# Ranks and list products interleaved chunk by chunk in the first gather stage

## The edit

The loop over blocks, with groups of four chunks of ranks put in, becomes a loop over the 196 chunks. For each chunk TensorE takes the rank products of that chunk and then its share of the list, three or four pairs (the share is even over the chunks, and a block of 8 pairs is cut where a share ends). VectorE makes the rank one-hot of the chunk four further on, then the one-hot block of the list if one starts in this share, then reads the rank. The products, one-hots and reads are as many as before, and each is the same; only the order on TensorE and VectorE differs.

```diff
--- before.py
+++ after.py
@@ -276,14 +276,14 @@
         self.nc.tensor.matmul(self.ps[0][:, 0:T], self.k.ident[:, :], self.so.base[:, self.d, :], start=True, stop=True)
         self.nc.tensor.matmul(self.ps[1][:, 0:T], self.k.ident[:, :], self.start[:, :], start=True, stop=True)
 
-    def one_hot(self, dve, g, s):
-        for i in range(4):
+    def one_hot(self, dve, g, s, only=range(4)):
+        for i in only:
             if past(g, 4):
                 dve.wait_ge(self.passed, 4 * g + i - 15)
             self.nc.vector.tensor_scalar(self.oh[:, 4 * s + i, :], self.so.iota16[:, 0:T], self.so.tile[:, self.d, bass.ds(chunk(g, i), 1)], None, ALU.is_equal).then_inc(self.hot, 1)
 
-    def prefix(self, t, g, s):
-        for i in range(4):
+    def prefix(self, t, g, s, only=range(4)):
+        for i in only:
             n = 4 * g + i
             slot = 4 * s + i
             t.wait_ge(self.hot, n + 1)
@@ -293,8 +293,8 @@
                 t.wait_ge(self.ranked, n)
                 self.nc.tensor.matmul(self.ps[1 - i % 2][:, 0:T], self.so.upto[:, :], self.oh[:, (slot - 1) % 16, :], start=False, stop=True, skip_group_check=True).then_inc(self.passed, 1)
 
-    def read(self, dve, g, s):
-        for i in range(4):
+    def read(self, dve, g, s, only=range(4)):
+        for i in only:
             n = 4 * g + i
             dve.wait_ge(self.prefixed, n + 1)
             if past(g, 1):
@@ -726,19 +726,20 @@
     def within(self, value, top):
         return self.nc.s_assert_within(value, 0, top, skip_runtime_bounds_check_because="clamped where the list is made")
 
-    def add(self, t, d, n, msg, list_of):
+    def add(self, t, d, n, msg, list_of, some=range(8)):
 
         hot = d * HOTS + n
-        if n % (STEP // 8) == 0:
-            i = n // (STEP // 8)
-            why = "places and chunks are clamped where the list is made"
-            words = 2 * STEP + 2 * (i % 2 == 0)
-            _, self.at = self.nc.values_load_multi_w_load_instructions(list_of[0:1, WORDS * i:WORDS * i + words], engines=[t.engine], min_val=0, max_val=msg.shape[1], skip_runtime_bounds_check_because=why)
-            if i % 2 == 0:
-                t.wait_ge(self.arrived, self.at[2 * STEP] & 127)
-                t.wait_ge(self.free, self.at[2 * STEP + 1] & 127)
-        t.wait_ge(self.hot, hot + 1)
-        for q in range(8):
+        if some[0] == 0:
+            if n % (STEP // 8) == 0:
+                i = n // (STEP // 8)
+                why = "places and chunks are clamped where the list is made"
+                words = 2 * STEP + 2 * (i % 2 == 0)
+                _, self.at = self.nc.values_load_multi_w_load_instructions(list_of[0:1, WORDS * i:WORDS * i + words], engines=[t.engine], min_val=0, max_val=msg.shape[1], skip_runtime_bounds_check_because=why)
+                if i % 2 == 0:
+                    t.wait_ge(self.arrived, self.at[2 * STEP] & 127)
+                    t.wait_ge(self.free, self.at[2 * STEP + 1] & 127)
+            t.wait_ge(self.hot, hot + 1)
+        for q in some:
             if 8 * n + q < PAIRS:
                 place = self.within(self.at[8 * n % STEP + q], (8 * BANKS - 1) * D)
                 chunk = self.within(self.at[STEP + 8 * n % STEP + q], msg.shape[1] - msg.shape[1] // C)
@@ -784,7 +785,8 @@
         emptied = s.sem("emptied")
         stored = [s.sem(f"stored{u}") for u in range(4)]
         rows_of = own.rearrange("p c w -> p (c w)")
-        ranks_at = [n * HOTS // CG for n in range(CG)]
+        upto = [c * 8 * HOTS // C for c in range(C + 1)]
+        steps_at = [[(n, range(max(a - 8 * n, 0), min(b - 8 * n, 8))) for n in range(a // 8, (b + 7) // 8)] for a, b in zip(upto, upto[1:])]
         with nc.Block() as block:
 
             @block.gpsimd
@@ -801,11 +803,10 @@
             def _(t):
                 pr.clear(t)
                 rk.begin(t)
-                for n in range(HOTS):
-                    for r in range(CG):
-                        if ranks_at[r] == n:
-                            rk.prefix(t, r, r % 4)
-                    pr.add(t, 0, n, rows_of, so.first_list)
+                for c in range(C):
+                    rk.prefix(t, c // 4, c // 4 % 4, [c % 4])
+                    for n, some in steps_at[c]:
+                        pr.add(t, 0, n, rows_of, so.first_list, some)
 
             @block.vector
             def _(dve):
@@ -813,14 +814,13 @@
                 rk.second_start(dve)
                 pr.match(dve, 0, 0)
                 rk.one_hot(dve, 0, 0)
-                for n in range(HOTS):
-                    if n + 1 < HOTS:
-                        pr.match(dve, 0, n + 1)
-                    for r in range(CG):
-                        if ranks_at[r] == n:
-                            if r + 1 < CG:
-                                rk.one_hot(dve, r + 1, (r + 1) % 4)
-                            rk.read(dve, r, r % 4)
+                for c in range(C):
+                    if c + 4 < C:
+                        rk.one_hot(dve, (c + 4) // 4, (c + 4) // 4 % 4, [c % 4])
+                    for n, some in steps_at[c]:
+                        if some[0] == 0 and n + 1 < HOTS:
+                            pr.match(dve, 0, n + 1)
+                    rk.read(dve, c // 4, c // 4 % 4, [c % 4])
                 rk.spots(dve)
 
             @block.scalar
```

## The computation

```python
msg = node_feats[src] + edge_feats
agg_sum = jax.ops.segment_sum(msg, dst, num_segments=N)
deg = jax.ops.segment_sum(jnp.ones((src.shape[0],), dtype=node_feats.dtype), dst, num_segments=N)
agg_mean = agg_sum / jnp.maximum(deg, 1.0)[:, None]
h = (1.0 + eps[0]) * node_feats + agg_mean
h = jax.nn.relu(_batchnorm(h @ W1 + b1, gamma1, beta1))
h = jax.nn.relu(_batchnorm(h @ W2 + b2, gamma2, beta2))
```

## The kernel as it stood

| | |
|---|---|
| time, median of 3 runs | 3878.38 us (3875.73 to 3881.05) |
| profiled execution: time, span | 3883.04 us, 3881.2 us |
| mean granted TensorE clock, whole span | 0.733 |
| first gather stage: first gather to start of last list product | 678.9 to 1154.8 us |
| TensorE matmuls busy, span / GpSimd / VectorE | 79% / 55% / 63% |

### Its profile

How to read it: one execution, slowest core, us unless ns; L and a number is a source line. 1 busy time by engine, 2 the same in 40 slices (tenths; PEclk the granted TensorE clock), 3 DMA queues, 4 the chain that set the end, 5 groups by cost and what they waited for, 6 DMA issues and landing times. The chain is left out here.

```text
span 3881.2 us, 57099 instructions
## 1 busy us (share of the span) xinstructions
PE 3065.8 (79%) x14649; PEld 2287.0 (59%) x14649; DVE 2447.8 (63%) x5072; ACT 1175.5 (30%) x3754; POOL 2123.2 (55%) x1771
## 2 busy tenths in 40 slices
PE   6660332788879989978578998978998997899888
PEld 1110000455554443266468888868888886888887
DVE  9980996555543336678635855862783784487376
ACT  0000220122222214366423443323343332334333
POOL 1000774888800000077568787728777764877874
PEclk9875555665655559978757977985995897698598
DMA  0001443222215435599614944851792683287275
GB/s 18 19 19 26 139 142 120 36 47 47 44 40 160 145 99 129 125 272 319 222 46 146 310 143 136 263 208 22 236 302 60 208 270 130 73 288 246 57 211 169
DMA packets 317980, 552.52 MB, mean 142 GB/s; under 512 B 89101, under 2 KB 89419, under 8 KB 317627
## 3 DMA queue, kind: packets, MB, share of 16 engines
q1 hardware_dynamic: 228155, 471.47, 36.5%
q0 software_dynamic: 78400, 52.30, 7.9%
q10 hardware_dynamic: 11200, 25.91, 2.4%
HBM read 267.89 MB, written 281.55 MB: 142 GB/s over the span
## 5 line engine op out<-in xcount | busy, mean ns | idle before, releaser
L770 POOL DMA_INDIRECT layer_msg<-m_tab,kept_other x1176 | 1386.3, 1179 | 535.6 <-issue 319.7
L745 PE MATMUL layer_ps_ring<-layer_msg,layer_oh 128*128 x7140 | 1122.3, 329 | 188.4 <-POOLq L56 126.3
L745 PEld LDWEIGHTS layer_ps_ring<-layer_msg,layer_oh 128*128 128x128 f32 x7140 | 1099.3, 244 | 244.6 <-issue 239.5
L723 DVE TENSOR_TENSOR layer_oh<-kept_lanes,kept_match 128x1024 f32<-128x1024 f32 x450 | 550.9, 1226 | 670.4 <-PE layer_ps_ring L745 669.4
L755 ACT ACTIVATE layer_mean<-layer_ps_ring,kept_inv 128x64 f32<-128x64 f32 x2400 | 525.1, 330 | 1249.6 <-PE layer_ps_ring L745 1248.1
L337 POOL DMA_INDIRECT sorted<-early_pay,early_spot x196 | 203.9, 1041 | 642.2 <-POOLq L93 582.7
L337 POOL DMA_INDIRECT sorted<-attr_attr,early_spot x196 | 193.7, 988 | 429.0 <-POOLq L93 369.5
L770 POOL DMA_INDIRECT msg_own<-h_tab,early_other x196 | 327.8, 1673 | 103.6 <-issue 57.9
L745 PE MATMUL edges_ps_ring<-msg_own,edges_oh 128*128 x1190 | 237.2, 386 | 80.3 <-DVE edges_oh L723 35.4
L745 PEld LDWEIGHTS edges_ps_ring<-msg_own,edges_oh 128*128 128x128 f32 x1190 | 226.9, 294 | 99.2 <-issue 99.1
L755 ACT ACTIVATE edges_mean<-edges_ps_ring,kept_inv 128x64 f32<-128x64 f32 x400 | 87.5, 330 | 429.4 <-PE edges_ps_ring L745 429.4
(11 more groups left out here) (247 smaller groups left out, 4243.1 us busy)
## 6 DMA issues: line engine op xcount, KB each, us to landing
layer_y<-y_tab SPq DMA_DIRECT2D x200, 256.0 KB, 4.6
m_tab<-layer_m SPq DMA_DIRECT2D x100, 512.0 KB, 4.4
layer_turned_in<-t_tab SPq DMA_DIRECT2D x150, 256.0 KB, 4.4
y_tab<-layer_y SPq DMA_DIRECT2D x150, 256.0 KB
z_tab<-layer_mean SPq DMA_DIRECT2D x150, 256.0 KB, 3.7
layer_z<-z_tab SPq DMA_DIRECT2D x150, 256.0 KB, 3.2
m_tab<-fin_m SPq DMA_DIRECT2D x50, 512.0 KB
t_tab<-layer_rows_t SPq DMA_DIRECT2D x100, 256.0 KB, 3.2
```

Of the source, the lines that this page charges most:

```text
L723: self.nc.vector.tensor_tensor(self.oh[:, at % 3], self.k.lanes[:, :].unsqueeze(1).to_broadcast([P, 8, P]), self.k.match[:, d, 8 * n:8 * n ...
L745: add = self.nc.tensor.matmul(self.ring[:, bass.ds(place, D)], self.oh[:, hot % 3, q, :], msg[:, bass.ds(chunk, D)], start=False, stop=Tru ...
L770: self.nc.gpsimd.indirect_dma_start(out=to(q), out_offset=None, in_=table, in_offset=bass.IndirectOffsetOnAxis(ap=index(q), axis=0), **({" ...
```

## Expected

TensorE, some 90 us behind the gathers, sets the stage's end: 402 us of work from about 687 ends near 1089, taken as 1096 instead of 1155. About 59 us saved gives 3819 us, range 3801 to 3848.

## Measured

Change in run time: -1.5%.

The kernel after the change takes 3817.44 us (median of 4 runs, 3813.08 to 3824.99) against 3877.06 us for the one before on the same chip (4 runs): ratio 0.9847, 95% interval 0.9832 to 0.9861, so 59.6 us or 1.5% faster.

A forecast was written before the change was run, and what follows sets the result against it.

The forecast's parts named there:

- The place of the cost: TensorE's blocks of four chunks of ranks: 4.43 us against 2.64, excess 1.79 us, 88 us over 49 blocks.
- read chain: In a rank block, each chunk's second product waits for VectorE's read of the one before; part of the 88 us.
- load gap: Behind the rank block, the just released sequencer loads the list's registers; part of the 1.79 us excess per block.
- the uncovered reads: VectorE's reads between rank products, with nothing else issued meanwhile; given as 102.5 us of idle weight loading.
- The late one-hots: One-hots of the list made late by VectorE, said to cost TensorE 35.4 us more in the stage.
- The help from the higher clock: Some TensorE products in the stage run at 0.13 us, against 0.23; residual waits take about as much back.
- 402 us: TensorE's own work in the stage at the slower rate: 1190 products, 273 us, and 391 rank products, 129 us.
- The gathers as a floor: Last row issued at 1064.7 us, about 12 us of products and ranks behind it: stage end no earlier than near 1077.
- The way to the slower side: Reads behind VectorE's 1.22 us one-hot stall 196 chunks: 98 us against 88 removed, about 3888 us; chance of slower 0.03.

## Afterwards

### Why the prediction was right, and which of its steps were not

The prediction was 3819 us with a range of 3801 to 3848; measured were 3817.44 us, against 3877.06 before.

**What removed the time.** The main cause is the register load of the list that stood right behind the rank products. In the kernel before, TensorE's sequencer was held by the wait for VectorE's read and only then loaded the registers with the places and chunks of the next pairs, with at most the last rank product left to run meanwhile. The trace times the 75 loads at 1.11 to 1.92 us, 1.59 in the median. Put ahead of the ranks, and nothing else changed, this load gave 3818.08 us against 3882.21 for the kernel before measured with it, as much as the whole change. The time from the last rank product to the first list product fell from 1.86 to 0.49 us at each of 49 places, 67.2 us in sum. In the kernel after, the loads are as many and as long, but reads run under list products, the sequencer is not held at the ranks, and most of the load is covered: the gap is 0.44 us in the mean, of which 0.33 us is the rank product itself. The idle in these gaps fell from some 75 to some 21 us, which is 54 of the 79 us that the ranks and the gaps behind them lost. The page "DMA: Bandwidth & Descriptors" of the Trainium skill gives a `tensor_load` a floor of about 600 ns in its section on latency and other measured facts; the trace agrees, as the shortest load here took 1.11 us.

**The place of the cost was right, its make-up was mixed.** The prediction put 88 us on the blocks of four ranks, from 4.43 us in one block against 2.64 us of work, as read chain (each rank waits for VectorE's read of the one before) and load gap together. Over the whole stage ranks and gap fell by 79.3 us, 54 of them in the gap and the rest in the chain. But it told the uncovered reads first, with 102.5 us of idle weight loading as their number. This number did not measure a cost: with the load alone moved it stayed at 100.8 us while the kernel became 64 us faster. The stretches of rank products took 139.5 us, where 343 intervals of 0.33 us (seven in each of 49) make 113 us, so all four-chunk read chains cost some 26 us. A weight load can wait behind VectorE while the matmuls queued ahead of it still run: before the matmuls of `upto` themselves that profile shows only 8.7 us of idle. (The prediction also calls the rows that GpSimd fetches edge rows; they are node rows, and nothing hangs on it.)

**The late one-hots were no cost.** The prediction added 35.4 us for one-hots of the list that VectorE made late, and set it against other waits. With them made a block earlier and nothing else changed, the kernel took 3885.41 us against 3888.16, no difference, and 39.5 us were still put down to them. With the register load moved, that idle vanished by itself.

**The help from the higher clock was a loss.** The prediction took all work at the lower clock, 402 us, and said that some products at 0.13 us would help. None did: the granted clock fell from 0.61 to 0.50 over the middle of the stage, and the time within the list rose from 238.7 us, those behind the last ranks counted, to 255.7.

**That the sum came out is partly luck.** TensorE's starts add up to 407.0 us, near the 402, but with other contents. The prediction took a list product as 0.23 us, the busy time of sixteen divided by sixteen, and that busy time holds the modelled end of the last one. From start to start it is 0.20 us in the kernel after (six in 1.17 us, from 901.70 to the next rank product at 902.87), so that 1190 of them take some 240 us and not 273. The 33 us too many were filled by 29.6 us of idle before list products, which the prediction had expected fast products to balance. In the same way the removed time measured 79 us, and not 88 with 35 beside it, and 17 of it went back in the list. The stage's last list product was expected by 1096 us and started at 1090.9.

**The gathers as a floor.** The prediction put this floor at 1077 us, with 12 us of work behind the last gather. The last gather was issued at 1064.2 us and the last list product started 26.7 us later. With half of the gathers left out the last list product started at 1076.7 us. So TensorE's own work would end about where the prediction put the end of the arrivals, the two together end 14 us later, and neither alone is the bound.

**The way to the slower side did not come.** It was that stalls of half a microsecond at each of 196 chunks would eat the gain. Weight loads of `upto` show no idle at all after the change, and ranks and gap take 151.3 us where 391 products at 0.33 us would take 129.

**Taking four chunks at once is not the main cost.** The kernel before with the load alone moved still takes ranks by four, and is as fast as the kernel after. With ranks by four again in the kernel after, and the list cut by the new even shares, 23 us of the 60 were kept: the gap behind the ranks stayed away (31.4 us), but idle inside the list came in its place (38 us against 12), put down in part to loads that stood behind a few products and in part to late one-hots of the list.

The 17 us in the list can be split by an estimate from the two traces. In the kernel before, 301 of the steps from one list product to the next without idle ran at the higher clock, 0.12 us each, and 830 at the lower, 0.216 us each; after the change all run at the lower clock, 0.200 us each. By these the lost clock cost some 30 us, and the shorter steps gave back about half. What stays open is why those steps became shorter, and how much the kernel after would gain at the higher clock before the arrivals stop it; no run held the clock fixed.

### What to carry to other kernels

Look at what the sequencer has to do between the last wait and the next product: a load of registers right behind a wait on another engine was paid almost in full here (moving it gave back 67 us at 49 places), and moving it ahead of the wait can be worth as much as a new order of the work. Do not add up idle times of weight loads, or the releasers named for a wait, as if they were costs; add the starts of the engine's instructions stretch by stretch, and test a releaser by making it earlier. When interleaving fills TensorE more evenly, check the granted clock of the stretch before counting on products at the faster rate.

### What was not expected of the hardware

Of the kernels before and after, the one with less idle time in the stage got the lower clock. The mean granted clock and the busy time from 720 to 1050 us (columns: length, busy time and count of PE, PEld, DVE, ACT, POOL; granted clock; DMA share; GB/s), of the kernel before, of the kernel with only the register load moved, of the kernel with the list's one-hots made a block earlier as well, and of the kernel after:

```profile
720.00:1050.00 330.00, 272.09 (x1153) 185.17 (x1153) 192.24 (x476) 86.45 (x333) 279.39 (x167) 0.61 0.27 46
```

```profile
720.00:1050.00 330.00, 311.45 (x1317) 218.66 (x1316) 222.33 (x550) 97.45 (x375) 280.31 (x164) 0.57 0.28 50
```

```profile
720.00:1050.00 330.00, 285.46 (x1336) 198.20 (x1337) 221.97 (x556) 99.12 (x382) 279.38 (x167) 0.67 0.29 51
```

```profile
720.00:1050.00 330.00, 317.04 (x1332) 274.45 (x1333) 227.92 (x554) 98.09 (x379) 279.69 (x166) 0.50 0.29 51
```

Matmuls were busy 272.09, 311.45, 285.46 and 317.04 of 330 us, and the clock was 0.61, 0.57, 0.67 and 0.50; 0.50 is 1.2 GHz throughout. Busy time alone misleads here, since the same products last longer at the lower clock. The last two kernels got through nearly the same number of matmuls in these 330 us, 1336 and 1332, one at 0.67 and the other at 0.50. In the timeline of the kernel with only the register load moved, the clock rises inside a block of eight rank products of 400 columns: those from 924.56 to 926.50 us take 0.50 to 0.54 us, the next 0.36 and 0.34, and the sixteen list products behind them take 1.99 us, where sixteen at the lower clock take 3.67 us in the kernel before. With ranks by four in the new shares it is the same: 0.37 us for the rank product at 914.41, late in its block. The kernel after has blocks of two rank products only, and its clock did not rise once from 720 us to the end of the stage.

"TensorE: Matmul & The Clock Gate" of the Trainium skill says under "What's actually happening" that the throttled state is the default and activity releases it. This case's rows do not bear that out for busy time: the kernel after, its matmuls busy 96% of these 330 us, stayed at 0.50, and the kernel before, busy 82%, was granted 0.61. In the rows the kernels differ in their order: those whose clock rose take eight rank products in a block, the one whose clock did not takes two. No run here changed that block alone, so it is a reading and not shown.
